# One-hot rows of destinations: kept in DRAM by GpSimd, or compared by VectorE in each pass

## The diff under test

`OneHotWriter` and `hot_dram` are taken out. In the three logits stages ScalarE's queue loads the destinations broadcast to 128 partitions (128 KB, as many as the one-hot rows had) into `local_dst`, and VectorE compares them there (`make_hot`) at each odd step, ahead of the step's wait for gathered rows. The load for the next pass is issued at the even step before, after ScalarE's sums of the previous odd step. In `value_logits_phase` VectorE makes the one-hot rows just ahead of those of `src_lo`.

```diff
-class OneHotWriter:
-    ...
-            self.nc.gpsimd.tensor_scalar(self.hot[:, u, :], self.local[:, u, :], self.k.iota_p[:, 0:1], None,
-                                         ALU.is_equal).then_inc(self.made[u], 1)
-            ...
-            pool.dma_start(self.k.hot_dram[:, ds((i * UO + u) * W, W)], self.hot[:, u, :]).then_inc(self.stored[u], 16)
...
-        one_hots = OneHotWriter(nc, ctx, k)
...
-                one_hots.load(sp)
-
-            @block.gpsimd
-            def _(pool):
-                one_hots.write(pool)
...
+        local = sb("local_dst", [P, 2, 2 * GROUP], BF16)
         hot = sb("one_hot", [P, 2, 2 * GROUP], BF16)
...
                         if u % 2 == 0:
-                            pe.wait_ge(*loaded[u // 2].done(i + 1))
+                            pe.wait_ge(*hot_made.done(2 * i + u // 2 + 1))
...
-                with dve.Fori(0, ITERS) as i:
+                def make_hot(i, h):
+
+                    dve.wait_ge(*loaded[h].done(i + 1))
+                    v.tensor_scalar(hot[:, h, :], local[:, h, :], k.iota_p[:, 0:1], None, ALU.is_equal
+                                    ).then_inc(hot_made.sem, 1)
+
+                def logits_of(i, more=True):
                     for u in range(U):
+                        dve.wait_ge(*picked.done(U * i + u + 1))
+                        if u % 2 and more:
+
+                            make_hot(i + 1, u // 2)
                         dve.wait_ge(*gathered[u].done(i + 1))
-                        dve.wait_ge(*picked.done(U * i + u + 1))
...
+                make_hot(0, 0)
+                make_hot(0, 1)
+                with dve.Fori(0, ITERS - 1) as i:
+                    logits_of(i)
+                logits_of(ITERS - 1, more=False)
...
-                def load_hot(i, h):
-
-                    act.dma_start(hot[:, h, :], k.hot_dram[:, ds((2 * i + h) * 2 * GROUP, 2 * GROUP)]
-                                  ).then_inc(loaded[h].sem, 16)
+                def load_local(i, h):
+
+                    act.dma_start(local[:, h, :], local_flat[:, ds((2 * i + h) * 2 * GROUP, 2 * GROUP)]
+                                  .partition_broadcast(P)).then_inc(loaded[h].sem, 16)
...
                     for u in range(U):
-                        if u % 2:
-
-                            act.wait_ge(*picked.done(U * i + u + 1))
-                            load_hot(i + 1, u // 2)
+                        if u % 2 == 0:
+
+                            act.wait_ge(*hot_made.done(2 * i + u // 2 + 1))
+                            load_local(i + 1, u // 2)
                         sum_terms(i, u)
...
 def value_logits_phase(nc, k):
...
-                    sp.dma_start(hot[:, n, :], k.hot_dram[:, ds((R * i + n) * N, N)]).then_inc(loaded[n].sem, 16)
+                    sp.dma_start(local[:, n, :], local_flat[:, ds((R * i + n) * N, N)].partition_broadcast(P)
+                                 ).then_inc(loaded[n].sem, 16)
...
                     dve.wait_ge(*loaded[n].done(i + 1))
+                    v.tensor_scalar(hot[:, n, :], local[:, n, :], k.iota_p[:, 0:1], None, ALU.is_equal)
                     v.tensor_scalar(lo_hot[:, n, :], lo[:, n, :], k.iota_p[:, 0:1], None, ALU.is_equal
                                     ).then_inc(lo_made.sem, 1)
```

More of the change, by code:

```diff
@@ L389, in close @@
             c.base += (n + c.ahead) * c.unit
-class OneHotWriter:
[L396 to L428, removed]
-            self.nc.gpsimd.tensor_scalar(self.hot[:, u, :], self.local[:, u, :], self.k.iota_p[:, 0:1], None,
-                                         ALU.is_equal).then_inc(self.made[u], 1)
-            pool.wait_ge(self.made[u], i + 2)
-            pool.sem_inc(self.passed)
-            pool.dma_start(self.k.hot_dram[:, ds((i * UO + u) * W, W)], self.hot[:, u, :]).then_inc(self.stored[u], 16)
[L434 to L442, removed]
 def norm_head(dve, x, w, var_made):
@@ L1129, in edge_logits_phase @@
         gathered = [k.count(f"rows_gathered{u}", 0, 32) for u in range(U)]
-        loaded = [k.count(f"one_hot_loaded{v}", 0, 16) for v in range(2)]
+        loaded = [k.count(f"local_dst_loaded{v}", 0, 16) for v in range(2)]
+        hot_made = k.count("one_hot_made")
+        local_flat = k.dloc_dram.rearrange("s (o e) -> o (s e)", o=1)
         kept = [k.count(f"slot_rows_kept{u}", 1, 16) for u in range(U)] if keep else ()
@@ L1228, in sum_terms @@
                     last.then_inc(dotted.sem, 1)
-                load_hot(0, 0)
-                load_hot(0, 1)
+                load_local(0, 0)
+                load_local(0, 1)
                 with act.Fori(0, ITERS - 1) as i:
                     for u in range(U):
-                        if u % 2:
-                            act.wait_ge(*picked.done(U * i + u + 1))
-                            load_hot(i + 1, u // 2)
+                        if u % 2 == 0:
+                            act.wait_ge(*hot_made.done(2 * i + u // 2 + 1))
+                            load_local(i + 1, u // 2)
                         sum_terms(i, u)
@@ L1242, in edge_logits_phase @@
         k.close(ITERS, *gathered, *loaded, *kept)
+        k.close(2 * ITERS, hot_made)
 def value_logits_phase(nc, k):
@@ L1256, in sb @@
             return ctx.enter_context(nc.sbuf_tensor(k.own(name), shape, dt))
+        local = sb("local_dst", [P, R, U * GROUP], BF16)
         hot = sb("one_hot", [P, R, U * GROUP], BF16)
@@ L2401, in program @@
         k.mask_dram = dram("mask_dram", [STEPS, GROUP], BF16)
-        k.hot_dram = dram("hot_dram", [P, STEPS * GROUP], BF16)
         k.slots_dram = dram("slots_dram", [P, TILES * (D + 4)])
```

## The computation

```python
def _transformer_conv(x, src, dst, ...):          # layer 1, twice, 4 heads
    q, k, v = ...
    alpha = einsum('ehc,ehc->eh', q[dst], k[src]) / sqrt(out_ch)
    alpha = softmax of alpha over the edges of each dst
    out = segment_sum(alpha[..., None] * v[src], dst, num_segments=n)

def _gatv2_block(x, edge_index, ...):             # layer 2
    m = x_l[src] + x_r[dst]
    logits = leaky_relu(m, 0.2) @ att

def _L3_gnn_ref(x, W, b, att_w, ..., e):          # layer 3
    m = x[src] @ W.T + b
    s = x[dst] @ W.T + b
    a = exp(leaky_relu(concatenate((m, s), axis=1) @ att_w.T, 0.2))
    n = segment_sum(a, dst, num_segments=n_nodes)
```

## Where the time went without the edit

| What | Before |
|---|---|
| time, median of 3 runs | 5364.48 us (5359.53 to 5375.7) |
| span of the profiled execution | 5384.4 us |
| busy share of the span | PE 59%, VectorE 58%, GpSimd 49%, ScalarE 38% |
| one-hot rows made by GpSimd | 711.9 to about 949 us |
| VectorE's last operation of the stage beside it | ends at 951.6 us |
| stage over `u_table`, 1070 to 1680 us | VectorE busy 403.3 us, GpSimd 428.6 us, DMA share 0.45 |
| stage over `q_table`, 2585 to 3191 us | VectorE busy 371.9 us, GpSimd 428.4 us, DMA share 0.72 |
| stage over `r_table`, 4009 to 4620 us | VectorE busy 321.4 us, GpSimd 431.2 us, DMA share 0.45 |
| `value_logits_phase`, 5045 to 5225 us | VectorE busy 143.4 us, PE 79.5 us |
| `mask_all<-mask_dram`, 128 KB broadcast | 3.0 us from issue to landing, median |
| `local_dst<-dloc_dram`, 256 KB broadcast | 3.5 us from issue to landing, median |

### Profiler output for the unedited kernel

The page is one execution under the profiler, slowest core; times in us unless marked ns, Lnnn a source line. Parts: engine busy times, 40 slices in busy tenths (PEclk is TensorE's granted clock), DMA queues, the critical chain, the costliest instruction groups (busy, mean ns, idle before and its releaser), DMA issues. The chain is left out here.

```text
span 5384.4 us, 95373 instructions
## 1 busy us (share of the span) xinstructions
PE 3184.5 (59%) x14992; PEld 2194.0 (41%) x15026; DVE 3137.3 (58%) x7176; ACT 2063.3 (38%) x9453; POOL 2637.9 (49%) x3039
## 2 busy tenths in 40 slices
PE   4666644466664997899655546777523333474344
PEld 3555533344443886444222224555421212363223
DVE  5555544666666775232566665555675555556786
ACT  0111112266664775100566655666502222363000
POOL 2777768076764665000577747676516776200000
PEclk9555566699997999899999988999855555576555
DMA  2232333044442333111677755666514444342230
GB/s 55 71 73 72 72 112 117 26 123 121 122 120 70 78 78 122 69 47 39 181 214 214 215 150 162 185 189 189 142 40 120 123 121 121 94 108 63 95 121 13
DMA packets 363555, 598.14 MB, mean 111 GB/s; under 512 B 64247, under 2 KB 250745, under 8 KB 362685
## 3 DMA queue, kind: packets, MB, share of 16 engines
q0 software_dynamic: 117296, 334.91, 23.2%
q1 hardware_dynamic: 198636, 218.98, 13.6%
q10 hardware_dynamic: 47520, 43.27, 2.8%
HBM read 496.30 MB, written 100.61 MB: 111 GB/s over the span
## 5 line engine op out<-in xcount | busy, mean ns | idle before, releaser
L1226 ACT ACTIVATE products<-products 128x128 f32<-128x128 f32 (+1 forms) x3080 | 911.9, 297 | 952.3 <-DVE products L1203 474.4
L1685 PE MATMUL window_sum<-weighted_rows,selection 128*128 128x258 f32 (+1 forms) x4400 | 1041.3, 392 | 280.8 <-ACT weighted_rows L1622 153.3
L1685 PEld LDWEIGHTS window_sum<-weighted_rows,selection 128*128 128x128 f32 x4400 | 835.5, 208 | 486.6 <-ACT weighted_rows L1622 237.9
L763 POOL DMA_INDIRECT src_rows<-h_dram,staged_src x880 | 838.3, 953 | 359.7 <-issue 242.7
L1622 ACT ACTIVATE weighted_rows<-src_rows,logits_conv 128x129 f32<-128x129 f32 x2200 | 692.0, 391 | 356.1 <-DMA src_rows<-v_dram,staged_src 233.1
L1182 DVE TENSOR_TENSOR products<-dst_rows,src_rows 128x258 f32<-128x258 f32 (+1 forms) x1320 | 596.7, 507 | 347.2 <-DMA src_rows<-k_dram,staged_src 151.4
L1226 ACT ACTIVATION_READ_ACCUMULATOR products<-products x3080 | 574.2, 186 | 0.0
L763 POOL DMA_INDIRECT src_rows<-v_dram,staged_src x440 | 433.1, 984 | 187.2 <-issue 85.3
L1162 PE MATMUL dst_rows<-u_table,one_hot 128*128 x2640 | 375.0, 293 | 241.2 <-DVE products L1182 230.4
L1162 PE MATMUL dst_rows<-q_table,one_hot 128*128 x1287 | 351.6, 412 | 257.1 <-DVE products L1182 207.1
L763 POOL DMA_INDIRECT g_rows<-g_dram,staged_src x440 | 418.0, 950 | 174.9 <-issue 119.0
(11 more groups left out here) (415 smaller groups left out, 4774.9 us busy)
## 6 DMA issues: line engine op xcount, KB each, us to landing
slots_dram<-src_rows SPq DMA_DIRECT2D x440, 132.0 KB
src_rows<-slots_dram SPq DMA_DIRECT2D x440, 132.0 KB, 2.1
one_hot<-hot_dram ACTq DMA_DIRECT2D x330, 128.0 KB
mask_all<-mask_dram SPq DMA_DIRECT2D x110, 128.0 KB, 3.0
local_dst<-dloc_dram SPq DMA_DIRECT2D x55, 256.0 KB, 3.5
hot_dram<-one_hot POOLq DMA_DIRECT2D x55, 256.0 KB, 3.6
src_rows<-h_dram,staged_src POOLq DMA_INDIRECT x880
src_lo<-lo_dram SPq DMA_DIRECT2D x55, 256.0 KB, 3.3
```

The source lines that it names most:

```text
L763: nc.gpsimd.indirect_dma_start(rows[:, u, j, 0:width], None, table, bass.IndirectOffsetOnAxis(ap=idx[:, r, 2 * u + j:2 * u + j + 1], axis= ...
L1226: last = nc.scalar.activation(part, part, ACT.Copy, accum_out=k.logits[:, h, ds(2 * U * i + 2 * u + j, 1)])
L1685: last = nc.tensor.matmul(pO[u][:, b, 0:bw], sel[:, u, j, :], msg[:, u, j, b * bw:(b + 1) * bw], start=(j == 0), stop=(j == 1))
```

## A guess before measuring

The three logits stages were taken to be bounded by the loop through the late load, no longer by GpSimd's gathers. Terms -22 + 27 + 290 = +295 us, taken as +270, gave 5635 us, range 5470 to 5760.

## On the chip

New time over old: 1.040, so slower.

The changed kernel takes 5580.94 us (5574.88 to 5591.85) against 5368.26 us of the kernel before in the same comparison: a ratio of 1.040, 95% interval 1.0381 to 1.0418, slower by 213 us. The forecast was 5635 us, in a range of 5470 to 5760.

The account below looks back on a forecast made before the run.

Parts of the forecast that it names:

- that loop: Three logits stages: late load, landing, comparison and products close a round trip above the gathers' 5.5 us for two steps.
- the comparison fits VectorE's idle time: Three logits stages: the comparison itself, about 0.25 us, fits VectorE's idle time; its load does not.
- The size of the loop: Two steps: 6.95 us over q_table, 6.4 over u_table, about 6.0 over r_table; about 155, 90 and 45 us more.
- the case in which the loop stays within the gathers' pace: Logits stages: broadcast lands in 2.5 us or less, or is issued earlier; time 5360 us; faster 0.04, within 0.3% 0.06.
- the one-hot rows cost little where they were made: Stage where GpSimd makes them: GpSimd works beside a stage whose own chain ends later, at 951.6 us.
- give 22 us back by contention: Same stage: VectorE's operations slowed beside GpSimd, twenty excesses of about 0.6 us and smaller ones; about 22 us back.
- The second comparison in `value_logits_phase`: TensorE waits on VectorE there, so a comparison of 486 ns, 55 times, is paid in full: about 27 us.

## Review

### Why the prediction was right, and one of its terms too large

**The main cause.** The kernel became slower because the load of the destinations is issued too late for VectorE, which wants it at its very next odd step. ScalarE's queue reaches the load only behind the sums of an odd step, about 1.2 to 1.5 us after VectorE's products end; it then lands after some 3 us or more; comparison and products follow; and the next load depends on those products. Two steps can't be shorter than that loop, and the three logits stages became 215 us longer. The prediction said so, and three runs bear it out. With the load issued two steps earlier and nothing else changed the kernel took 5375.32 us, within 0.3% of the kernel before (ratio 1.0013, interval 1.0001 to 1.0026). With the load issued one step later it took 6139.23 us, in one run. With the comparisons left out and the waits kept it still took 5567.72 us.

**That the comparison fits VectorE's idle time.** Right, in these stages: with the early load all 330 comparisons are made, 0.35 us each at the median, and the stages over `u_table`, `q_table` and `r_table` take 604.5, 600.0 and 618.4 us where they took 606.0, 603.0 and 608.5 us. GpSimd's gathers set the pace again. Only the `r_table` stage is some 10 us longer; GpSimd's own operations there took 443 us, where they took 431 before, and why is open.

**The size of the loop: the step that was too large.** The prediction put the stages over `q_table`, `u_table` and `r_table` at 155, 90 and 45 us more, 290 in all; they became 119, 77 and 19 us longer, 215 in all. Two steps take 6.56 us over `q_table`, 6.21 over `u_table` and 5.70 over `r_table`, where 6.95, 6.4 and about 6.0 were forecast. The mis-sized term is the way from the load's issue to VectorE's products, landing and comparison together. Over `q_table` it was put at 4.1 + 0.35 = 4.45 us, and over `u_table` at 3.75 us. On average over 108 loads of a stage of the changed kernel it is 4.05 and 3.54 us, and 3.44 us over `r_table`. The rest of the loop held: over `q_table` the next load is issued 2.60 us after the products start, where 1.3 + 1.2 us were forecast.

The landings come to some 3.7, 3.2 and 3.1 us on average. This is an estimate from these distances, less about 0.37 us that passed on average from a landing to the products where both are known. The trace keeps the landing only for every second load, those into the second buffer, and these were the faster ones over `q_table`: their products start 3.79 us after the issue at the median, against 4.25 us for the loads into the first buffer. Why the two differ is open. The kept landings, over nearly the whole of a stage, first `q_table` and then `u_table`:

```profile
DMA to landing us min/median/max: 3.0/3.4/3.8
```

```profile
DMA to landing us min/median/max: 2.9/3.0/3.8
```

The 4.17 us from which the prediction took its 4.1 came from a transfer behind which TensorE was seen to wait, and ended at the start of a matmul. TensorE waited in that way some 40 times in the 330 loads, so a load found by its waiter is one of the late ones. And the transfer was in earlier than that matmul says: the weight load, which reads the same one-hot rows, starts at 2806.10 us, 3.93 us after the issue at 2802.17 us.

```profile
2806.10 0.98 PEld L1162 LDWEIGHTS dst_rows<-q_table,one_hot 128*128 128x128 bf16 x6 [1.97 <-issue]
```

There were slips beside it. Turns of 6.4 and 6.0 us against the gathers' 5.5 us give 99 and 55 us, not 90 and 45. The 5360 us of the case in which the loop stays within the gathers' pace is 5369 us by its own terms. And the products that the load was read to follow by 1.2 us are those of an even step, not of an odd one, as ScalarE's queue had its load there then; the changed kernel's load follows the odd step's products by 1.17 and 1.49 us, so this did no harm.

**That the one-hot rows cost little where they were made, and give 22 us back by contention.** The stretch ahead of the first logits stage became 24.6 us shorter. VectorE's part of the stage beside GpSimd's work went from 240.3 to 221.9 us, with its slow operations back at 826 ns (from 1439) and 172 ns (from 804). With GpSimd's comparisons put back alone, without loads or stores, 11 us of that came back, so comparisons by themselves hold VectorE up. What the loads and stores added was not separated: the operation that had gone from 804 to 172 ns came back to 253 only. The Trainium skill, page "SBUF — State Buffer", section "SBUF: two separate sides", says that VectorE and GpSimd share one pair of ports, that VectorE's operations with two SBUF inputs, or in a two-port mode, need it, and that the engine that comes second blocks for the whole operation. The trace agrees in part: in the run with GpSimd's comparisons alone, two operations with two SBUF inputs took 1127 and 1232 ns on average in place of 826 and 825, and the reduction, with one input, stayed at 821. But another operation with two inputs stayed at 825, and a copy with one input went from 486 to 603; whether that copy ran in a two-port mode, no view here shows. A smaller part was missed: GpSimd did bound the stage's end. From VectorE's last operation to its first of the next stage 5.5 us passed before (951.63 to 957.17) and 0.7 us after, so 4.8 us of the gain is the wait for GpSimd's end, not contention.

**The second comparison in `value_logits_phase`: 27 us forecast, 21.4 measured.** That it is paid in full is right; its price is the distance to the next operation, not its duration. Two comparisons in a row start 0.40 us apart, though each lasts 0.49:

```profile
5303.54 0.48 DVE L1254 TENSOR_SCALAR one_hot<-local_dst,iota_p 128x1024 bf16<-128x1024 bf16 x1 [0.54 <-issue]
5303.94 0.48 DVE L1255 TENSOR_SCALAR one_hot_lo<-src_lo,iota_p 128x1024 bf16<-128x1024 bf16 x1
```

55 times 0.40 us is 22 us.

**What no term had.** The stretches that the change doesn't touch became 13.6 us shorter in the profiled execution, 9.4 us of it between the `q_table` and `r_table` stages. The profiled execution of the kernel before spans 5384.4 us, more than any of its 17 timed runs took (5356.31 to 5376.84 us), so this need not belong to the change. TensorE's granted clock between those two stages, by stretches of 100 us, was 0.93 to 0.98 of full speed in most of the stage before and 0.98 to 1.00 after, so at or near the upper of its two levels (2.4 GHz) in both. Whether that has a part in it was not tested.

### What to carry to other kernels

When a load moves from an engine that wants it late to one that wants it soon, follow the chain from the event that lets it be issued to the event that needs it, and back: if the consumer's own work gates the next issue, that round trip is a floor for the loop, however small the work and however idle the engines. A buffer often comes free earlier than the place where the load stands in its queue; moving the issue to that point brought back 206 us here. For the length of such a loop take many transfers into every buffer, not one that a waiter made visible, and the distance from start to start of back-to-back operations, not their durations.

### What the runs showed of the hardware that was not expected

- Leaving out an operation in the loop did not shorten the loop by that operation. The comparison takes 0.27 us from start to start and began 0.10 us after the landing; without it VectorE's next work began 0.20 to 0.32 us after the landing. Only 0.05 to 0.16 us were saved in a turn, and the whole kernel gained 13 us where 79 were expected.
- Of the broadcast loads of 128 KB whose landing the trace keeps, every second one, none landed in less than 2.9 us in the changed kernel; the median was 3.0 us at a DMA share of 0.42 and 3.4 us at 0.62. The Trainium skill, page "DMA: Bandwidth & Descriptors", section "Anatomy of one DMA", has a fixed part of about 2.0 us and a part by size, fitted for transfers that GpSimd issues; for 128 KB that makes an estimate of 2.3 us. These loads, issued by ScalarE's queue, are slower than that by 0.6 us or more, and the measurement decides.
- TensorE's lookups slowed down in the changed `q_table` stage (matmuls of 472 ns on average where they took 412, at a granted clock of 0.83 where it was 0.94 before, both means of stretches that mix the two levels, 1.2 and 2.4 GHz) while it waited longer for VectorE (304.8 us, where it was 207.1), and this cost little: VectorE waited 14 us for them there.
